# First layer in five pieces: three chunks in three passes, four in full precision, and another order of the copies

## What was changed

Five chunks in three passes and two in fp32 become three and four. The pieces become (0), (1), (2), (3, 4), (5, 6), each with its own load. `high` has one buffer in place of two. PE turns `x` right after piece 0, and its fills stand after pieces 1, 3 and 4. ACT does both `prod` copies of step s - 1 before it begins the copies for step s + 1, which now come last in the step, in one go. The seven blocks of a top layer go 2, 2, 2, 1 on four steps.

```diff
-PIECES = ((0,), (1, 2), (3, 4), (5, 6))
+PIECES = ((0,), (1,), (2,), (3, 4), (5, 6))
-TOP_BLOCKS = (3, 2, 1, 1)
+TOP_BLOCKS = (2, 2, 2, 1)
+TOP_PLACES = (0, 2)
-        high = sb("high", [P, 2, SPLIT_CHUNKS, COLS], F32R)
+        high = sb("high", [P, SPLIT_CHUNKS, COLS], F32R)
...
             for s in range(STEPS):
                 layer1(s, 0)
+                turn_x(s)
                 if s:
                     turn_x1(s - 1)
+                layer1(s, 1)
                 fill(s, 0)
-                layer1(s, 1)
                 if s:
                     multiply_layers(s - 1, 0)
+                layer1(s, 2)
+                if s:
+                    multiply_layers(s - 1, 1)
+                layer1(s, 3)
                 fill(s, 1)
-                layer1(s, 2)
-                if s:
-                    multiply_layers(s - 1, 1)
-                turn_x(s)
+                layer1(s, 4)
                 fill(s, 2)
-                layer1(s, 3)
...
             def round_high(s, piece):
                 act.wait_ge(made, NP * s + piece + 1)
-                if s >= 2:
-                    act.wait_ge(used, NP * (s - 2) + piece + 1)
+                if s:
+                    act.wait_ge(used, NP * (s - 1) + piece + 1)
...
+            def prepare(s):
+                copy_first(s)
+                for piece in range(SPLIT):
+                    round_high(s, piece)
+
+            prepare(0)
             for s in range(STEPS):
                 if s:
                     copy_x1(s - 1)
+                    end_fill(s - 1, 2)
                     copy_x1t(s - 1)
+                end_fill(s, 0)
+                if s:
+                    copy_prod(s - 1, 0)
+                    copy_prod(s - 1, 1)
+                end_fill(s, 1)
                 if s + 1 < STEPS:
-                    copy_first(s + 1)
-                    round_high(s + 1, 0)
-                    round_high(s + 1, 1)
-                end_fill(s, 0)
-                if s:
-                    copy_prod(s - 1, 0)
-                if s + 1 < STEPS:
-                    round_high(s + 1, 2)
-                end_fill(s, 1)
-                if s:
-                    copy_prod(s - 1, 1)
-                end_fill(s, 2)
+                    prepare(s + 1)
...
+                multiply_fields(s, 4)
+                spread_x(s)
```

More of the change, by code:

```diff
@@ L305, in layer1 @@
                     if piece < SPLIT:
-                        nc.tensor.matmul(out_ps[:, :], ws_h[0:K, c, :], high[0:K, s % 2, c, :], start=start, stop=False)
-                        nc.tensor.matmul(out_ps[:, :], ws_l[0:K, c, :], high[0:K, s % 2, c, :], start=False, stop=False)
+                        nc.tensor.matmul(out_ps[:, :], ws_h[0:K, c, :], high[0:K, c, :], start=start, stop=False)
+                        nc.tensor.matmul(out_ps[:, :], ws_l[0:K, c, :], high[0:K, c, :], start=False, stop=False)
                         last = nc.tensor.matmul(out_ps[:, :], ws_h[0:K, c, :], low[0:K, c, :], start=False, stop=stop)
@@ L397, in fill @@
                 u, blocks = top_blocks_in(s)
-                if i < len(blocks):
-                    top_layers(u, blocks[i])
+                if i in TOP_PLACES[:len(blocks)]:
+                    top_layers(u, blocks[TOP_PLACES.index(i)])
             pe.wait_ge(consts_loaded, 16 * CONSTS)
@@ L406, in _ @@
                 layer1(s, 0)
+                turn_x(s)
                 if s:
                     turn_x1(s - 1)
+                layer1(s, 1)
                 fill(s, 0)
-                layer1(s, 1)
                 if s:
                     multiply_layers(s - 1, 0)
-                fill(s, 1)
                 layer1(s, 2)
@@ L416, in _ @@
                     multiply_layers(s - 1, 1)
-                turn_x(s)
+                layer1(s, 3)
+                fill(s, 1)
+                layer1(s, 4)
                 fill(s, 2)
-                layer1(s, 3)
             end = STEPS - 1
@@ L446, in round_high @@
                 act.wait_ge(made, NP * s + piece + 1)
-                if s >= 2:
-                    act.wait_ge(used, NP * (s - 2) + piece + 1)
+                if s:
+                    act.wait_ge(used, NP * (s - 1) + piece + 1)
                 at = chunks_of(piece)
-                nc.scalar.copy(high[0:K, s % 2, at, :], z[0:K, s % ZS, at, :]).then_inc(split_high, 1)
+                nc.scalar.copy(high[0:K, at, :], z[0:K, s % ZS, at, :]).then_inc(split_high, 1)
             def copy_x1(s):
@@ L498, in end_fill @@
                 u, blocks = top_blocks_in(s)
-                if i < len(blocks):
-                    end_top(u, blocks[i])
+                if i in TOP_PLACES[:len(blocks)]:
+                    end_top(u, blocks[TOP_PLACES.index(i)])
                 if i == len(L2_FIELDS) - 1 and layer2_in(s) is not None and s % GROUP == GROUP - 1:
@@ L505, in _ @@
             nc.scalar.copy(ws_h[:, :, :], ws_a[:, :, :]).then_inc(ws_ready, 1)
-            copy_first(0)
-            for piece in range(SPLIT):
-                round_high(0, piece)
+            def prepare(s):
[3 more added lines that the diff above has]
+            prepare(0)
             for s in range(STEPS):
@@ L519, in _ @@
                     copy_prod(s - 1, 0)
+                    copy_prod(s - 1, 1)
+                end_fill(s, 1)
                 if s + 1 < STEPS:
-                    round_high(s + 1, 2)
-                end_fill(s, 1)
-                if s:
-                    copy_prod(s - 1, 1)
-                end_fill(s, 2)
+                    prepare(s + 1)
             end = STEPS - 1
             copy_x1(end)
+            end_fill(end, 2)
             end_top(3, 0)
@@ L557, in take_low @@
                     dve.wait_ge(used, NP * (s - 1) + piece + 1)
-                nc.vector.tensor_tensor(low[0:K, at, :], z[0:K, s % ZS, at, :], high[0:K, s % 2, at, :],
+                nc.vector.tensor_tensor(low[0:K, at, :], z[0:K, s % ZS, at, :], high[0:K, at, :],
                                         ALU.subtract).then_inc(split_low, 1)
@@ L588, in _ @@
             nc.vector.tensor_tensor(ws_l[:, :, :], ws_a[:, :, :], ws_h[:, :, :], ALU.subtract).then_inc(ws_ready, 1)
[L589 to L597, removed]
-                if s:
-                    spread_x(s - 1)
+            for s in range(STEPS):
+                multiply_fields(s, 0)
+                multiply_fields(s, 1)
+                take_low(s, 0)
+                multiply_fields(s, 2)
+                take_low(s, 1)
+                multiply_fields(s, 3)
+                take_low(s, 2)
+                multiply_fields(s, 4)
+                spread_x(s)
 def kernel(**inputs):
```

## The program it belongs to

```python
e = stack([tbl_f[ids[:, f]] for f in range(39)], axis=1)        # 1024 x 39 x 16
z  = einsum('bmd,bnd->bdmn', e, e).reshape(b, 16, 39 * 39)      # layer 1
x1 = einsum('bdp,po->bod', z, W0)                               # 128 outputs
z  = einsum('bmd,bnd->bdmn', e, x1).reshape(b, 16, 39 * 128)    # layer 2
x2 = einsum('bdp,po->bod', z, W1)
h = concat([sum(x1, -1), sum(x2, -1), dense_ctx])
y = relu(relu(h @ W_top1 + b_top1) @ W_top2 + b_top2) @ W_top3
```

## Baseline

| what | value |
|---|---|
| time, median of 3 | 506.72 us |
| the profiled execution, own time / span | 507.27 us / 505.4 us |
| mean granted clock of TensorE | 0.929 |
| busy: PE / POOL / DVE / ACT | 427.3 / 335.5 / 254.9 / 199.4 us |
| `high` casts, ACT L450 | 86.8 us, x96 |
| `low` subtractions, DVE L558 | 100.1 us, x96 |
| starts of one chunk's three fp32r passes (L306, L307, L308 at 302.30, 302.53, 302.77 us) | 0.23 to 0.24 us apart |
| starts of weight loads of the fp32 instructions (L310 at 208.97, 209.40 us) | 0.43 us apart |
| chain that ended last | POOL 29%, DMA 27%, SP's queue 18%, PE 15%, issue 10% |

### Its profile

One profiled execution on the slowest core, in us unless ns is written; L12 is line 12 of the kernel. 1 busy time (PEld: TensorE's weight loads), 2 busy tenths in 40 slices (PEclk: granted clock), 3 DMA queues, 4 the chain that ended last, 5 costly groups with the idle time before them and its releaser, 6 DMA issues.

```text
span 505.4 us, 6598 instructions
## 1 busy us (share of the span) xinstructions
PE 427.3 (85%) x2412; PEld 312.3 (62%) x2412; DVE 254.9 (50%) x263; ACT 199.4 (39%) x309; POOL 335.5 (66%) x316
## 2 busy tenths in 40 slices
PE   7945476548898889899999888699999786999997
PEld 7933354336675557567776656477767663677695
DVE  2052455535556565655666656646667545356000
ACT  1021243333444444444455444344455344244322
POOL 6777777777777777777778777777777777200000
PEclk9977777788799889999999999899999899899999
DMA  3187677876656665666566666656665666550000
GB/s 99 33 212 195 175 187 173 198 186 185 176 162 179 177 189 155 202 182 181 162 181 174 185 164 177 183 169 163 185 183 152 165 180 179 177 164 1 1 1 0
DMA packets 51802, 78.29 MB, mean 155 GB/s; under 512 B 13141, under 2 KB 31066, under 8 KB 51770
## 3 DMA queue, kind: packets, MB, share of 16 engines
q1 hardware_dynamic: 41786, 75.29, 50.8%
q0 software_dynamic: 9984, 2.58, 5.8%
HBM read 73.49 MB, written 4.35 MB: 154 GB/s over the span
## 4 chain that ended last, share of the span: by engine, by line
POOL 29%; DMA 27%; SPq 18%; PE 15%; issue 10%; ACT 0%; DVE 0%; POOLq 0%
POOL emb L288 26%; DMA rows<-emb 21%; SPq L226 9%; PE l_ps L356 4%; DMA emb<-in_tables,rows_at 3%; POOL extra L279 3%; SPq L224 3%; SPq L199 3%; SPq L206 2%; DMA z<-rows 2%; PE x_ps L310 1%; PE prod_ps L342 1%; PE mlp_ps L379 1%; PE mlp_ps L384 1%; PE x_ps L306 1%
## 5 line engine op out<-in xcount | busy, mean ns | idle before, releaser
L288 POOL DMA_INDIRECT emb<-in_tables,rows_at x288 | 309.1, 1073 | 87.7 <-issue 86.5
L549 DVE TENSOR_TENSOR z<-z,first_ps 126x1024 f32<-126x1024 f32 (+1 forms) x128 | 138.0, 1085 | 188.9 <-DMA z<-rows 133.5
L450 ACT CAST high<-z 126x1024 fp32r<-126x1024 f32 (+1 forms) x96 | 86.8, 905 | 118.9 <-DVE z L549 115.0
L558 DVE TENSOR_TENSOR low<-z,high 126x1024 fp32r<-126x1024 f32 (+1 forms) x96 | 100.1, 1043 | 12.9 <-PE x_ps L308 12.8
L306 PE MATMUL x_ps<-high,ws_h 126*128 126x512 f32 x160 | 86.7, 542 | 11.9 <-DVE low L558 11.9
L342 PE MATMUL prod_ps<-xb,x1t 64*128 64x160 f32 x512 | 55.7, 339 | 48.3 <-ACT prod L471 48.3
L356 PE MATMUL l_ps<-prod,w_sb 128*128 128x128 f32 x624 | 85.0, 284 | 0.0
L342 PEld LDWEIGHTS prod_ps<-xb,x1t 64*128 64x128 f32 x512 | 39.3, 198 | 72.9 <-ACT prod L471 55.7
L356 PEld LDWEIGHTS l_ps<-prod,w_sb 128*128 128x128 f32 x624 | 77.1, 196 | 3.6 <-issue 3.6
L310 PE MATMUL x_ps<-z,ws_a 126*128 126x512 f32 x128 | 67.6, 655 | 0.0
L307 PE MATMUL x_ps<-high,ws_l 126*128 126x512 f32 x160 | 65.9, 412 | 0.0
(11 more groups left out here) (38 smaller groups left out, 233.4 us busy)
## 6 DMA issues: line engine op xcount, KB each, us to landing
z<-rows SPq DMA_DIRECT2D x96, 504.0 KB
first<-rows SPq DMA_DIRECT2D x32, 252.0 KB
z<-rows SPq DMA_DIRECT2D x32, 252.0 KB
emb<-in_tables,rows_at POOLq DMA_INDIRECT x288
rows<-emb SPq DMA_DIRECT2D x32, 72.0 KB
w_sb<-in_w SPq DMA_DIRECT2D x3, 640.0 KB, 10.5
rows<-emb SPq DMA_DIRECT2D x32, 54.0 KB
weights<-in_wt SPq DMA_DIRECT2D x2, 512.0 KB
```

What stands on the lines that cost most here:

```text
L288: pool.indirect_dma_start(emb[:, s % EMBS, j, :], None, tables, bass.IndirectOffsetOnAxis(ap=rows_at[:, g, at:at + 1].bitcast(U32), axis=0 ...
L450: nc.scalar.copy(high[0:K, s % 2, at, :], z[0:K, s % ZS, at, :]).then_inc(split_high, 1)
L549: nc.vector.tensor_tensor(z[0:K, s % ZS, at, :], z[0:K, s % ZS, at, :], first_ps[0:K, :].unsqueeze(1).broadcast_to([K, n, COLS]), ALU.mult ...
L558: nc.vector.tensor_tensor(low[0:K, at, :], z[0:K, s % ZS, at, :], high[0:K, s % 2, at, :], ALU.subtract).then_inc(split_low, 1)
```

## Forecast, written ahead of the run

SP's loop of write, wait and loads was taken to bound the kernel until 258 us, then POOL's gathers. 507 us, less 14 for PE's lateness, plus 1 for PE's extra work and 3 for the sixth load, gave 497 us, range 487 to 508.

## Measured

The edit saved 2.8% of the run time.

The changed kernel takes 492.86 us, the median of 4 runs (487.49 to 493.83), against 506.32 us before, now also the median of 4 runs. The ratio is 0.9717, with a 95% interval of 0.9647 to 0.9787. All ratios and intervals here are worked out from executions that are not in the chip's slower state, so they need not equal the quotient of the medians beside them. The profiled execution is the fastest of the four: 487.49 us, span 485.6 us, mean granted clock 0.968.

What follows compares the result with a forecast made beforehand.

Steps and rivals of the forecast that it cites:

- PE's lateness: PE waiting for ACT, counted once at the end: step 31's layer 1 ends at 464 us, not 478, 14 us less.
- PE's extra work: Two chunks in fp32, two instructions instead of three passes: 0.3 us more per step, about 1 us in the last steps.
- The sixth load: One more load issue in SP's loop, mostly hidden in the write wait: 0.2 us for each of 16 steps, 3 us.
- The strongest way to the other side: SP's loop pays the extra issue fully, 13 us, delaying POOL; PE regains half its lateness: 514 us; slower had chance 0.17.
- POOL's rate: From 258 us on, POOL's gathers, which never pause, were taken to bound the kernel.

## Afterwards

### Why the prediction was right in its range and direction, and which step of it failed

The prediction was 497 us, from 507 - 14 + 1 + 3. The measured medians are 506.32 and 492.86 us. The main cause of the outcome is double. About half of the gain is PE's lateness, which the new order of PE's, ACT's and DVE's work took away. The other half is POOL's gathers, which the 1,024-column `low` subtractions of DVE had held up, and which the prediction did not see. With the order alone, the five chunks in three passes kept, the kernel took 500.28 us against 505.57 us. With the new pieces alone, in the old order, it took 497.93 us in one set of runs and 500.62 us in another, against 505.57 and 505.88 us.

That the time fell into the range is in part luck. In the profiled pair the forecast gained 4 us too much on PE's lateness, paid 3 us for a sixth load that cost nothing, and missed 10 us ahead of the last loads.

PE's lateness, 14 us. The prediction said that ACT rounds `high` of the next step before it copies `prod` (PE's products, out of PSUM) for this one, that PE therefore runs late, and that this counts once, behind the last loads. The mechanism is seen, the size was too large. From the issue of step 31's loads to the end of its layer 1 the kernel before took 36.3 us and the changed one 25.2 us. Of these 11.1 us 1.3 us came back behind layer 1, where the new order put a block of work that stood ahead of it: 9.8 us net. Step 31's loads are only a mark: in both kernels the chain that ended last goes from the loads of step 29 to PE, which then hardly pauses, and counted from those loads the changed kernel is 11.3 us shorter. PE's wait for ACT's `prod` copy, 18.8 us between 150 and 400 us before, is gone. Its last long wait before the end, 4.4 us up to 428.2 us, was for ACT's copy of a top layer and not for `prod`: ACT had waited 3.4 us for the next step's `z` first. Behind it the granted clock was 0.50 for 4 us and 0.72 for 4 us, where it is 1.00 in the changed kernel; by an estimate from these figures, 4 x 0.50 + 4 x 0.28, up to 3 us of the lateness are this clock. With the order alone and the chunks as before, the stretch is 26.4 us. The new pieces alone shorten it to 31.4 and 33.3 us. ACT's copies were not moved by themselves in any run.

PE's extra work, 1 us. The size of 0.3 us a step holds. In the changed order, from the top layer's block at the end of step 30 to the end of layer 1 of step 31, with PE never idle and the clock at 1.00, PE takes 12.97 us with three chunks in three passes (443.97 to 456.94 us) and 12.68 us with five (457.62 to 470.30 us). In the old order at nearly the same clock PE is busy 427.3 us with five and 437.7 us with three, 0.3 us a step again. The changed kernel's 427.3 us were measured at a mean clock of 0.968, the kernel before's at 0.929, so the two equal figures do not show that the work is equal.

The sixth load, 3 us. The prediction charged SP's loop 0.2 us for each of 16 steps. That is too much: the loop's period is 12.69 us with six loads and 12.67 us with five, and the time 492.9 against 493.3 us. The strongest way to the other side, 13 us for the full issue, is refuted by the same run. SP's wait for the write grew from 141.4 to 152.5 us in all when one load was taken away.

The step that failed is the one that took POOL's rate as given. The prediction said that from 258 us the bound is POOL's gathers, "which never pause", and let the change touch them only by a delay of 3 us. It had read the idle time before the gathers and not their durations, though the gather in its own chain of waits, at 257.81 us, took 2.00 us. They were of two kinds, 0.94 us and up to 2.00 us, with a mean of 1,073 ns, and the long ones began inside a `low` subtraction. These rows of the kernel before, from its timeline, show one of each:

```profile
214.84 0.94 POOL L288 DMA_INDIRECT emb<-in_tables,rows_at  x1 [0.30 <-issue]
...
221.06 1.22 DVE L558 TENSOR_TENSOR low<-z,high 126x1024 fp32r<-126x1024 f32 x1
...
221.14 1.96 POOL L288 DMA_INDIRECT emb<-in_tables,rows_at  x1 [0.30 <-issue]
```

The change cuts `low` from 512 + 1,024 + 1,024 columns to three times 512. The gathers' mean falls to 978 ns, they end at 402.4 and not 433.1 us, and the last loads are issued 10.0 us earlier where the prediction had them 3 us later; some 2 of the 10 us were this execution's own, gained by step 7. Two runs show that this is the cause. With the order of the changed kernel and the wide `low` put back, the gathers take 1,078 ns and end at 435.2 us, and the last loads are issued at 444.0 us. With the kernel before left as it was except that `low` is a copy of `z`, one SBUF operand and not two, for 99.3 us of DVE in place of 100.1, the gathers take 949 ns, end at 394.1 us, and the time falls from 505.57 to 499.37 us (ratio 0.9813, 0.9701 to 0.9924).

The Trainium skill's page "SBUF — State Buffer", section "Who interferes with whom", states that a VectorE instruction with two SBUF inputs contends with a GpSimd instruction that reads SBUF. The gathers take their row numbers, `rows_at`, from SBUF. The traces agree: gathers during the 1,024-column `low` (two SBUF inputs) took 1.61 us in the mean in the kernel before, those during the `z` product (one in PSUM) 0.94 us, and those during the one-input `low` 0.94 us.

Why did gathers that end 31 us earlier bring only 10 us at the loads? Because POOL is now ahead of its use. When gathers no longer set the pace, SP's loop does: write the rows, wait for them to land, issue the loads, at 12.7 us a step. The chain of the changed kernel is 42% DMA and 32% SP's queue, with 6% for POOL. When the rest of the hold was taken out of the changed kernel too, with `low` as a copy of `z`, the gathers ended 8 us earlier still and the last loads were issued at 434.3 us, no earlier than the 431.95 us of the changed kernel; it took 490.57 us, ratio 0.9697 against 0.9717, which is no difference that these intervals separate.

The two parts add up in the medians: 5.3 us for the order and 5 to 8 us for the pieces make 10 to 13 us, against 13.5 us measured. The intervals are wide, 2.6 to 10.6 us for the order and 1.3 to 13.9 us for the pieces, so the halves are not sharp. Open is how much of the pieces' part is the shorter hold and how much is ACT's and DVE's smaller load. The run with the hold taken out of the kernel before gives 6.2 us by the hold alone, in the same range, but the pieces also cut PE's wait for `prod` from 18.8 to 5.9 us. Open too is the part of TensorE's clock over the whole run: its mean was 0.929 before, 0.968 in the profiled run of the changed kernel, 0.932 with the order alone and 0.942 with one operand in `low`. These are single executions: the changed kernel's others had 0.951 to 0.958. No run separates the clock from PE having fewer pauses.

### What to carry to other kernels

Where a chain runs through an engine that never idles, look at the spread of its instructions' durations, not only at its waits: two kinds of the same instruction, 0.94 and 1.96 us here, mean that another engine holds it, and the timeline names which. A two-operand VectorE instruction on SBUF beside gathers issued by GpSimd costs a gather that begins inside it up to 1.0 us here, for an instruction of 1.22 us, so make it narrow, or leave it one operand in SBUF. And let an engine that serves the current step do so before it waits for the next step's data; the lateness that this saves is paid out once, at the end: 9.8 us here.

### What the runs showed of the hardware

A gather that began behind the start of a two-operand SBUF instruction of VectorE ended 0.8 us after that instruction did: 1.95 us with 1.14 us of it left, 1.31 us with 0.48 us left. It was 0.94 to 0.96 us where less than about 0.15 us was left, 0.94 us where the gather began first, and 0.94 us during instructions with one SBUF operand, a reduction of the same width among them (65 gathers, none above 0.95 us). VectorE was not held in its turn: its 1,024-column `low` instructions took 1.21 to 1.29 us in the kernel before, and 1.21 to 1.22 us with one operand.

The issue of one DMA more, 0.8 us, on a queue that waits for its own earlier write cost nothing that could be measured: 12.69 against 12.67 us per step.

TensorE's granted clock fell behind a pause. In the kernel before PE was idle for 4.4 us up to 428.2 us, and the granted clock, 2.4 GHz at 1.00, was 0.50 from 428 to 432 us, which is the lower level of 1.2 GHz, and 0.72 from 432 to 436 us.
